# Feed-forward input rows and split expert weights prepared during the last attention head; a second shared chunk ahead of the expert loop

**Profiler page.** One profiled execution on the slowest core, in us unless ns is written; L12 is line 12 of the kernel. 1 busy time (PEld: TensorE's weight loads), 2 busy tenths in 40 slices (PEclk: granted clock), 3 DMA queues, 4 the chain that ended last, 5 costly groups with the idle time before them and its releaser, 6 DMA issues. The chain is left out here.

```text
span 1694.1 us, 22935 instructions
## 1 busy us (share of the span) xinstructions
PE 1469.3 (87%) x7400; PEld 1098.4 (65%) x7401; DVE 754.6 (45%) x1453; ACT 637.6 (38%) x1085; POOL 387.7 (23%) x368
## 2 busy tenths in 40 slices
PE   5987899579999847899999999983889799999998
PEld 3565454265666635778787887773767588788833
DVE  6977541675000145765774666664621222113400
ACT  0134220224555423675775766763311122221100
POOL 0000300304222464011111111110022454741200
PEclk9999899857999977899999999995799899999999
DMA  3000894034666762134343343346043556652201
GB/s 109 0 0 0 301 385 181 12 118 122 219 201 221 206 173 63 25 57 61 46 65 56 48 57 43 49 61 199 1 103 92 161 194 222 204 176 70 69 28 33
DMA packets 116061, 187.71 MB, mean 111 GB/s; under 512 B 23325, under 2 KB 45853, under 8 KB 115991
## 3 DMA queue, kind: packets, MB, share of 16 engines
q0 software_dynamic: 41392, 75.28, 21.0%
q1 hardware_dynamic: 74579, 111.50, 19.4%
q10 hardware_dynamic: 20, 0.00, 0.0%
HBM read 95.77 MB, written 70.41 MB: 98 GB/s over the span
## 5 line engine op out<-in xcount | busy, mean ns | idle before, releaser
L1173 POOL DMA_DIRECT2D X<-OUTS x80 | 67.7, 847 | 395.2 <-ACT OUTS L1302 312.2
L1239 DVE TENSOR_TENSOR PTL<-turn,PTH 125x1000 fp32r<-125x1000 f32 (+1 forms) x160 | 121.9, 803 | 38.6 <-ACT PTH L1315 38.0
L265 PE MATMUL pA<-hot_src,hot_dst 125*125 125x500 bf16 (+1 forms) x576 | 114.6, 359 | 22.2 <-DVE hot_src L222 22.2
L1218 DVE CUSTOM_DVE_ANT_0 PROB<-score,NM 125x1250 f32<-125x1250 f32 x80 | 116.5, 1456 | 18.3 <-PE score L1386 18.2
L1056 PEld LDWEIGHTS mbank<-SLOTST,W 128*128 128x128 f32 x752 | 93.3, 198 | 44.6 <-issue 43.6
L1315 ACT ACTIVATE PTH<-turn 125x1000 fp32r<-125x1000 f32 (+1 forms) x160 | 102.1, 690 | 51.5 <-PE turn L1421 51.1
L948 DVE SCALAR_TENSOR_TENSOR X<-RES,m_WEIGHT,X 125x512 f32<-125x512 f32 x40 | 29.8, 751 | 202.8 <-DMA RES<-m_rows_out,m_INDEX 202.6
L265 PEld LDWEIGHTS pA<-hot_src,hot_dst 125*125 125x125 bf16 x576 | 74.5, 143 | 60.6 <-DVE hot_src L222 31.8
L1056 PE MATMUL mbank<-SLOTST,W 128*128 128x128 f32 x752 | 96.5, 283 | 17.1 <-issue 10.9
L1294 ACT ACTIVATE PROB<-PROB,TOP 125x1250 f32<-125x1250 f32 x80 | 107.2, 1340 | 10.9 <-DVE TOP L1218 10.1
L1421 PE MATMUL turn<-IDENT,PROB 125*125 125x125 f32 x800 | 105.5, 280 | 6.5 <-DVE PTL L1239 6.0
(11 more groups left out here) (362 smaller groups left out, 2988.4 us busy)
## 6 DMA issues: line engine op xcount, KB each, us to landing
X<-OUTS POOLq DMA_DIRECT2D x80, 250.0 KB, 3.9
W<-w SPq DMA_DIRECT2D x32, 512.0 KB, 4.8
WRAW<-out_w POOLq DMA_DIRECT2D x16, 1024.0 KB, 6.8
f_rows_in<-BLANK SPq DMA_DIRECT2D x2, 7424.0 KB, 53.2
m_rows_out<-BLANK SPq DMA_DIRECT2D x1, 14080.0 KB, 40.3
SLOTS<-f_rows_in SPq DMA_DIRECT2D x50, 256.0 KB, 2.7
m_rows_out<-OUT SPq DMA_DIRECT2D x47, 256.0 KB
f_rows_out<-BLANK SPq DMA_DIRECT2D x1, 6912.0 KB, 46.2
```

Source lines behind the costliest of these rows:

```text
L265: last = nc.tensor.matmul(blocks5(out), hot_dst[:, s * TP:(s + 1) * TP], five(hot_src[:, s * N + c0:s * N + c0 + w]), start=opening and s ...
L1218: nc.vector.tensor_tensor_reduce(out=five(PROB[u % 3][:, :]), in0=blocks5(score[0:TP, 0:1280]), in1=five(k.NM[:, u % NT, :]), scale=1.0, s ...
L1239: nc.vector.tensor_tensor(pt_tiles(PTL, u, t0, n), turn_tiles(t0, n), pt_tiles(k.PTH, u, t0, n), ALU.subtract).then_inc(prob_low, 1)
```

**Starting point.**

- median of 3: 1694.0 us (1688.58 to 1694.18)
- profiled execution, its own time: 1695.83 us
- span of its profile: 1694.1 us
- mean granted TensorE clock: 0.924
- TensorE matmul busy: 1469.3 us (87%)
- VectorE busy: 754.6 us (45%)
- ScalarE busy: 637.6 us (38%)
- GpSimd busy: 387.7 us (23%)

**Reference program.**

```python
x = x + _L1_gnn_ref(_layernorm(x), edge_index, ...)      # 8 heads of 64: scores, softmax, message, out @ W_ff.T
def _L1_ffn_ref(x, ...):                                  # H = 1024, 2 groups of 4 experts, K = 2
    flat = (x - mu) * rsqrt(var + LN_EPS) * ln_scale + ln_bias
    out_shared = swiglu(flat @ shared_in_w.T) @ shared_out_w.T + shared_out_b
    g_idx = argmax(flat @ group_gate_w.T + group_bias)
    e_sel = expert logits of that group + expert_bias
    topv, topi = top_k(softmax(e_sel), 2); topv = topv / (sum(topv) + 1e-8)
    h_expert = swiglu(flat @ expert_in_w.T)               # one input product for all experts
    routed = cnt @ expert_out_bias + sum over e of comb[:, e] * (h_expert @ expert_out_weight[e].T)
    return out_shared + routed
x = x + _L1_ffn_ref(x, ...)
```

**Modification.** For the last head VectorE reads the output product from PSUM, scales it and adds it to `X` (`finish`), and takes the row's statistics there too, in place of ScalarE's scaling and the adding DMA. The expert input weights and the gate's weights are loaded during the attention; ScalarE and VectorE split the expert weights in four pieces at four of its last steps. The buffers of the feed-forward block are laid out anew for it. The feed-forward block begins with the normalisation, in another order, and transposes into several banks. Two more half tiles' gated products are taken ahead of the sorting. Two shared chunks, not one, are multiplied ahead of the loop over experts.

```diff
...
+def shared_memory(nc, *tiles):
+
+    with ExitStack() as here:
+        return [here.enter_context(nc.sbuf_tensor(n, s, t)) for n, s, t in tiles]
+
+
+def gap(name, size):
+    return name, [128, size], F32
...
+    PREPARED = [LAST - 8, LAST - 7, LAST - 5, LAST - 3]
...
+                sp.wait_ge(proj_mm, 3 * HEADS)
+                for j, row in enumerate((d["ln_scale"], d["ln_bias"])):
+                    sp.dma_start(k.LNROWS[:, j, :], row.rearrange("(a n) -> a n", a=1).to_broadcast([TP, D])).then_inc(k.scale_in, 16)
+                sp.wait_ge(v_mm, 3 * HEADS // 2)
+                sp.dma_start(k.GW[:, :, :], d["gate_w"].rearrange("(c p) e -> p c e", p=128)).then_inc(k.gate_in, 16)
+                sp.dma_start(k.GB[:, :], d["gate_b"].rearrange("(a n) -> a n", a=1).to_broadcast([TP, G2 + R2])).then_inc(k.gate_in, 16)
+                for h in range(2):
+                    if h:
+                        sp.wait_ge(masked, UNITS - NT + 3)
+                    for q in range(2):
+                        c0 = H2 * q + 512 * h
+                        sp.dma_start(k.WEX[:, h, q, :, :], d["in_w"][1, :, c0:c0 + 512].rearrange("(c p) f -> p c f", p=128)).then_inc(k.wex_in[h], 16)
...
-                for t in range(NT):
-                    add_out(UNITS - NT + t)
                 for p in range(2):
-                    pool.wait_ge(out_added[p], 16 * len(range(p, UNITS, 2)))
+                    pool.wait_ge(out_added[p], 16 * len(range(p, UNITS - NT, 2)))
...
+                def finish(u):
+
+                    t = u % NT
+                    dve.wait_ge(ff_mm, u + 1)
+                    dve.wait_ge(den_step, 2 * (u // 5) + 2)
+                    dve.wait_ge(out_added[u % 2], 16 * ((u - NT) // 2 + 1))
+                    nc.vector.scalar_tensor_tensor(out=k.X[:, t, :], in0=ff[0:TP, :], scalar=DEN[:, u:u + 1], in1=k.X[:, t, :],
+                                                   op0=ALU.mult, op1=ALU.add).then_inc(ff_scaled, 1)
+                    dve.wait_ge(ff_scaled, u + 1)
+                    nc.vector.bn_stats(k.STATS[:, t, :], k.X[:, t, :]).then_inc(k.stats, 1)
+                    dve.wait_ge(k.stats, t + 1)
+                    nc.vector.bn_aggr(k.MV[:, t, :], k.STATS[:, t, :]).then_inc(k.moments, 1)
+
+                def expert_low(i):
+
+                    dve.wait_ge(k.wex_high, i + 1)
+                    nc.vector.tensor_tensor(k.WEXLOW[:, i // 2, i % 2, :, :], k.WEX[:, i // 2, i % 2, :, :], k.WEXHIGH[:, i // 2, i % 2, :, :],
+                                            ALU.subtract).then_inc(k.wex_low, 1)
                 for s in range(LAST + 1):
                     g, t = divmod(s, PLACE)
...
                         mask(unit(s, MASK))
                     if unit(s, TURN) is not None:
                         prob_rest(unit(s, TURN))
+                    u = unit(s, OUT)
+                    if u is not None and u >= UNITS - NT:
+                        finish(u)
                     u = unit(s, MESSAGE)
                     if u is not None and u % 2 == 0:
                         message_rest(u // 2)
+                    if s in PREPARED:
+                        expert_low(PREPARED.index(s))
...
+                def expert_high(i):
+
+                    act.wait_ge(k.wex_in[i // 2], 32)
+                    act.wait_ge(masked, UNITS - 4 if i < 2 else UNITS)
+                    nc.scalar.activation(k.WEXHIGH[:, i // 2, i % 2, :, :], k.WEX[:, i // 2, i % 2, :, :], ACT.Copy).then_inc(k.wex_high, 1)
+
                 for s in range(LAST + 1):
                     g, t = divmod(s, PLACE)
                     if unit(s, TURN) is not None:
                         prob_first(unit(s, TURN))
-                    if unit(s, OUT) is not None:
-                        scale_out(unit(s, OUT))
+                    u = unit(s, OUT)
+                    if u is not None and u < UNITS - NT:
+                        scale_out(u)
                     u = unit(s, MESSAGE)
                     if u is not None and u % 2 == 0:
                         message_first(u // 2)
...
                             ff_first(g)
                         if t == 4 and g % 2 == 0:
                             v_first(g // 2)
+                    if s in PREPARED:
+                        expert_high(PREPARED.index(s))
+                act.wait_ge(k.moments, NT // 2)
+                nc.scalar.activation(k.STD[:, 0:NT // 2], k.MV[:, 0:NT // 2, 1], ACT.Sqrt, bias=k.EPSQ[0:TP, 0:1], scale=1.0 + EPS).then_inc(k.std, 1)
...
                     load_slots(0, q, slice(0, 128))
+                sp.wait_ge(D2.table_done, 1)
+                total = D2.total(sp)
                 sp.wait_ge(win_low, 2)
-                sp.wait_ge(in_mm, 6)
-                load_win(2)
+                for j in (2, 3):
+                    sp.wait_ge(in_mm, 6 * (j - 1))
+                    load_win(j)
                 for q in range(2):
                     sp.wait_ge(slots_turned[q], 1)
                     load_slots(1, q, slice(128, 256))
-                sp.wait_ge(D2.table_done, 1)
-                total = D2.total(sp)
...
-                for j in range(3, HC):
+                for j in range(4, HC):
                     sp.wait_ge(in_mm, 6 * (j - 1))
                     load_win(j)
...
-                for s in range(NT + 3):
-                    if s < NT:
-                        t = s
-                        nc.vector.bn_stats(k.STATS[:, t, :], k.X[:, t, :]).then_inc(stats, 1)
-                        dve.wait_ge(stats, t + 1)
-                        nc.vector.bn_aggr(k.MV[:, t, :], k.STATS[:, t, :]).then_inc(moments, 1)
-                    if 1 <= s <= NT:
-                        t = s - 1
-                        if t == 0:
-                            dve.wait_ge(scale_in, 32)
-                        if t >= ROWS:
-                            dve.wait_ge(turned, t - ROWS + 1)
-                        dve.wait_ge(moments, t + 1)
-                        nc.vector.scalar_tensor_tensor(out=XN[:, t % ROWS, :], in0=k.X[:, t, :], scalar=k.MV[:, t, 0:1], in1=ROW[:, 0, :],
-                                                       op0=ALU.subtract, op1=ALU.mult).then_inc(centred, 1)
-                        dve.wait_ge(std, t + 1)
-                        nc.vector.reciprocal(k.RSTD[:, t:t + 1], k.STD[:, t:t + 1]).then_inc(rstd, 1)
-                        dve.wait_ge(rstd, t + 1)
-                        dve.wait_ge(centred, t + 1)
-                        nc.vector.scalar_tensor_tensor(out=XN[:, t % ROWS, :], in0=XN[:, t % ROWS, :], scalar=k.RSTD[:, t:t + 1], in1=ROW[:, 1, :],
-                                                       op0=ALU.mult, op1=ALU.add).then_inc(rows_done, 1)
-                    if s in (3, 5):
-                        for i in (s - 3, s - 2):
-                            dve.wait_ge(wex_high, i + 1)
-                            nc.vector.tensor_tensor(piece(WEXLOW, *divmod(i, 2)), piece(WEX, *divmod(i, 2)), piece(WEXHIGH, *divmod(i, 2)),
-                                                    ALU.subtract).then_inc(wex_low, 1)
-                    if s >= 3:
-                        low_rows(s - 3)
-                for m in range(2):
-                    expert_rows(m)
+                def centre(t):
+
+                    if t >= ROWS:
+                        dve.wait_ge(turned, t - ROWS + 1)
+                    nc.vector.scalar_tensor_tensor(out=XN[:, t % ROWS, :], in0=k.X[:, t, :], scalar=k.MV[:, t, 0:1], in1=k.LNROWS[:, 0, :],
+                                                   op0=ALU.subtract, op1=ALU.mult).then_inc(centred, 1)
+
+                def normalise(t):
+
+                    dve.wait_ge(centred, t + 1)
+                    dve.wait_ge(rstd, 1 + 2 * t // NT)
+                    nc.vector.scalar_tensor_tensor(out=XN[:, t % ROWS, :], in0=XN[:, t % ROWS, :], scalar=k.RSTD[:, t:t + 1], in1=k.LNROWS[:, 1, :],
+                                                   op0=ALU.mult, op1=ALU.add).then_inc(rows_done, 1)
+
+                def invert(part):
+
+                    dve.wait_ge(k.std, part + 1)
+                    here = slice(NT // 2 * part, NT // 2 * (part + 1))
+                    nc.vector.reciprocal(k.RSTD[:, here], k.STD[:, here]).then_inc(rstd, 1)
+
+                dve.wait_ge(k.scale_in, 32)
+                invert(0)
+                for t in range(ROWS):
+                    centre(t)
+                    normalise(t)
+                low_rows(0)
+                invert(1)
+                for t in (3, 4):
+                    centre(t)
+                    normalise(t)
+                low_rows(1)
+                for t in (5, 6):
+                    centre(t)
+                    normalise(t)
+                expert_rows(0)
+                for t in (2, 3):
+                    low_rows(t)
+                for t in (7, 8, 9):
+                    centre(t)
+                    normalise(t)
+                expert_rows(1)
+                for t in (4, 5, 6):
```

(107 more changed lines are left out.)

56 lines of the change are left out of this document (14 added, 42 removed).

**After the run.** New time over old: 0.9775, so faster.

The changed kernel takes 1651.91 us (median of 4 runs, 1648.53 to 1658.64) against 1691.66 us for the kernel before (median of 4; the 1694.0 us above, from which the prediction starts, is the median of the first three of them). The ratio is 0.9775, 95% interval 0.9754 to 0.9797: about 39.7 us saved. The profiled executions are 1653.64 us (span 1651.8) and 1695.83 us (span 1694.1), 42 us apart.

What follows compares the result with a forecast made beforehand. TensorE was taken as the limit where the change acts, except in two holes: between attention and feed-forward, and before the expert loop. Gains of 22 and 10 us gave 1694 - 22 - 10 = 1662 us, range 1648 to 1680.

Steps and rivals of the forecast that it cites:

- The first hole: TensorE's 20.57 us idle between attention and feed-forward; early loads, statistics and weight splits were to gain 22 us.
- The price in the tail: In the attention's last ten steps, 26 us more VectorE work against some 15 us to spare; tail grows by 13 us.
- The barrier: Between the attention's tail, ending about 1156, and the feed-forward block: 4 us.
- The expert products: In the feed-forward block, twenty half tiles at 5.7 us, 114 us; about 132 with transposes, gates and a slow start.
- The second hole: Before the expert loop, TensorE waits for slots and GpSimd's split of expert 1; a second shared chunk there gains 10 us.
- The loads of the chunks behind the loop: Shared chunks behind the expert loop keep their load wait, so nothing changes there.
- the two gains: 22 us between attention and feed-forward, and 10 us before the expert loop, both subtracted from 1694 us.
- The strongest way to slower: VectorE stretches the attention's last steps, tail grows 45 us, second chunk gives nothing: 1705 us; chance of slower 0.03.

**Why the prediction was right in its time and wrong on two of its reasons.**

The main cause. The kernel became 39.7 us faster, and put back step by step the parts are worth: the new order of the feed-forward opening together with the second shared chunk 24.0 us (1691.65 to 1667.69 us), the early loads 6.2 us (to 1661.49), the last head's rows and statistics on VectorE 12.7 us (to 1648.75), and the splits of the expert weights in the attention minus 3.2 us (to 1651.91). By the ratios to the kernel before on the same chip these are 22.7, 6.1, 14.0 and minus 4.7, so each is good to one or two microseconds. The second chunk, undone alone, is worth 6.3 us by the medians and 4.7 by the ratios, so some 18 us, the largest part, are left for the new order of work, for which the prediction had no term of its own. That number is a difference of runs; no run undid the order alone. The traces place most of it. With rows, splits and loads all put back, the twenty half tiles of expert products take 134.7 us against 145.1 in the kernel before, and the stretch ahead of them 29.9 against 32.5, together 13 us. The largest wait that went with the old order is one of 5.5 us of TensorE for gated products that stood behind the sorting in VectorE's order. Another 3.1 us lie behind the expert products: with one chunk ahead in both, the stretch from there to the end of the last chunk is 282.4 us in the new order and 285.5 in the old, since TensorE's queue reads the ends of the table before the chunk and no longer between the slots and the first product.

The first hole was forecast right in size. TensorE was idle for 20.6 us between attention and feed-forward, and 3.8 us now; the stretch from the last output product to the first expert product fell from 32.5 to 9.0 us. The prediction credited the early loads, statistics and weight splits alike. The runs showed that it is mostly the rows, then the loads, and not the splits: with the last head's rows scaled by ScalarE and added by a DMA again, and the statistics in the next block, the kernel took 1667.85 us instead of 1651.91, and the stretch was 21.3 us instead of 9.0. From the issue of that last adding DMA to the next block 8.6 us passed in each of four kernels (1144.71 to 1153.27 before, and 1153.03 to 1161.64, 1141.24 to 1149.88 and 1138.98 to 1147.62 in three with the DMA put back), and 0.3 us from the last statistics where VectorE adds the rows itself. The other 4 us of the stretch are the statistics of five row tiles, which then stand between the block's start and the first transposition. The profile gives 3.9 us from the issue of such a DMA to its landing; the other 4.7 us are with the meeting of the engines behind it, and no run says what fills them. The Trainium skill, "DMA: Bandwidth & Descriptors", section "Anatomy of one DMA — SWDGE (gpsimd) path", gives 2.0 us plus the bytes at 436 GB/s for a transfer issued by GpSimd. By that page of the Trainium skill 250 KB would take an estimated 2.6 us; the trace has 3.9 us, and the trace decides. The Trainium skill, "DMA: Bandwidth & Descriptors", section "SWDGE vs HWDGE vs iDMA", has accumulation only in DMAs that GpSimd issues; no run here tried another engine.

The price in the tail was undersized. The prediction let it grow by 13 us, having counted 26 us of VectorE work into 15 us of slack; it grew by 17. VectorE was busy for 23.75 us of the 25 from 1120 to 1145, against 10.18 of 20 before; TensorE waited 9.1 us for low parts of messages (2.4 before) and had a granted clock of 0.86. Put back in turn, the splits are 8.5 of the 17 us (75.0 to 66.5), the rows and statistics 5.1 (to 61.4) and the early loads 2.9 (to 58.5). So the four subtractions, 9 us of work, lengthened the tail by almost as much, and the rows, 16 us of work, by a third of it.

The barrier, the time from the attention's last work to the next block, was oversized, 4 us against 0.3. That cancelled most of the error on the tail: counted from the last query projection, the first expert product came after 84.0 us, forecast at 81 to 82. Here luck helped.

The expert products were oversized most. The prediction gave them 132 us, counting 5.7 us for a half tile and 18 us for transposes, gates and a slow start; they took 124.7. The last fourteen took 78.2 us, so 5.6 each; 20 make 112 and 13 us are left. Of the 20.4 us that were saved, 15 are waits of the old opening that are gone: 7.1 us for gated products, most of it behind the sorting in VectorE's order, 3.3 for the gate's bias, 3.2 for normalised rows. The other 5 fall into stretches of unlike clock. From 1170 TensorE is fully busy at a granted clock of 1.00, the level of 2.4 GHz; before, it had 0.53 there, near the level of 1.2 GHz, after the idle stretch.

That splits done early pay was the first wrong reason. With the splits late and the loads early the kernel took 1648.75 us; with the loads of the expert weights late as well, so that nothing of them is prepared in the attention, 1647.23 us. In the opening ScalarE and VectorE had room for 8 us of rounding and 9 us of subtraction while TensorE worked on other pieces (TensorE waited 0.3 us for a low part); in the attention's tail VectorE had none. The intervals of 0.9747 [0.9726, 0.9768] and 0.9775 [0.9754, 0.9797] overlap by a little, so that the early splits lose is likely and that they gain nothing is shown.

The second hole was right in size by luck, for the stretch behind the expert products, and wrong in part of its cause. The prediction counted 10 us for the second chunk alone; from the last expert product to the end of the last chunk the changed kernel is 10.6 us shorter (274.9 against 285.5). But with one chunk ahead instead of two the kernel took 1658.24 us, only 6.3 more. The prediction took the 12 us in which TensorE was idle between 1320 and 1360 for a wait for slots and for GpSimd's split of expert 1, and for a hole that a chunk fills. The wait for slots was there, 7.5 us, and 5.6 with one chunk in the new order. The other, 4.35 us, was the second wrong reason: it was not a wait for GpSimd but TensorE's own queue reading eight ends of the sorted table, from 1342.4 to 1347.6, ahead of a product of expert 0. It went away with one chunk too, because the reading was moved ahead of the chunk. By the traces the second chunk is worth 7.5 of the 10.6 us, and the other 3.1 come without it.

The loads of the chunks behind the loop were forecast to stay as they were. The chain before has such a load of 10.2 us behind its first chunk, with 2.7 us of waiting on TensorE; in the changed kernel the chain has none, and TensorE waits 3.4 us there for a chunk that is rounded only behind the loop. In sum that changes little.

All in all the two gains were forecast at 32 us. Counted from the last query projection they are 37.5: the opening gave 5 us more than its 22, since the expert products were oversized by more than the tail was undersized. That the time still fell into the range, near its lower end, owes something to errors that cancelled.

The strongest way to slower, a tail 45 us longer, did not come. VectorE did hold up TensorE there, but the tail grew by 17 us.

**What to carry to other kernels.**

Before moving work ahead into an earlier stage, look at which engine has room in exactly those steps: the same four subtractions cost 8.5 us where VectorE was full and 3.5 us where they ran beside matmuls. What paid at the end of a block was to take the last DMA out of it, by letting a compute engine write the result itself; the load that the next block needs first is worth issuing early, while the expert weights, needed some microseconds later, gained nothing by it. When several parts are changed together, put each back alone: here one of them was carried by the others. And before a wait is priced by the name that the profile gives it, see whether that engine's result is needed there at all, and what the waiting engine's own queue is doing.

**What the runs showed of the hardware that was not expected.**

A block whose last work is a DMA issued by GpSimd was followed by the next block only 8.6 us after that issue, four times alike, though such a DMA lands in 3.9 us; a block that ended in VectorE's work was followed in 0.3 us. Four loads of 1 MB issued together at the start of a block, with two small loads and those of the first chunk's weights behind them, gave the first half of the expert weights 7.8 us after the block's start (1140.22 to 1148.01). Reading eight numbers of a table into TensorE's queue, with their checks, took 5.2 us, 0.65 us each (1342.42 to 1347.60), and TensorE stood idle for 4.35 us by it.
